# Deformable sampling: where the coefficients are summed, how many spread banks the ring has, and which engine makes the factors of the weights

### What is the reference?

```
d = jnp.arange(-1, 2); dy, dx = jnp.meshgrid(d, d, indexing='ij')
py = row + base[:, 0] + off[..., 0]
px = col + base[:, 1] + off[..., 1]
y0, x0 = jnp.floor(py), jnp.floor(px); ty, tx = py - y0, px - x0
sampled = gather(y0, x0, (1 - ty) * (1 - tx)) + gather(y0, x0 + 1, (1 - ty) * tx) \
        + gather(y0 + 1, x0, ty * (1 - tx)) + gather(y0 + 1, x0 + 1, ty * tx)
out = jnp.einsum('nhwgk,nhwgkc->nhwgc', mask, sampled)
out = out.reshape(n, L, c) @ op_w.T
```

### What does the change do?

A moves from SBUF into two PSUM banks, and the ring of spread banks shrinks from five to three. ScalarE makes the factors max(-o, 0), 1 - |o| and max(o, 0) of both axes in four operations at tap 2; VectorE makes the weights out of them in four multiplications over 864 elements (with a broadcast operand) in place of two or more operations per factor. The nine additions now begin at tap 9 and not at tap 13, and the split waits for all four of ScalarE's copies before its first subtraction.

```diff
-        A = sb(nc, st, "s_A", [P, TPC, GROUPS, WIN5])
+        fac = sb(nc, st, "s_fac", [P, 2, 3, TPC, GK])
-        NB = 5
+        NB = 3
+        p_A = ps(nc, st, "s_A", (P, 2 * CH))
+        A = p_A[:, 0:TPC * GROUPS * WIN5].rearrange("p (t g w) -> p t g w", t=TPC, g=GROUPS)
...
+                def factors(c):
+                    off = OM[:, bass.ds(c * TPC, TPC), 0:2 * GK].rearrange("p t (a k) -> p a t k", a=2)
+                    if not known(c) or c:
+                        act.wait_ge(step, c * STEPS)
+                    act.activation(fac[:, :, 1], off, ACT.Abs).then_inc(sized, 1)
+                    act.activation(fac[:, :, 0], off, ACT.Relu, scale=-1.0)
+                    act.activation(fac[:, :, 2], off, ACT.Relu)
+                    act.wait_ge(sized, c * 2 + 1)
+                    act.activation(fac[:, :, 1], fac[:, :, 1], ACT.Copy, scale=-1.0, bias=1.0).then_inc(sized, 1)
...
+                        if t == 2 and (not known(c) or c + 2 < NCH):
+                            factors(c + 2)
...
-                WEIGHT_STEPS = 17
+                WEIGHT_STEPS = 13
...
-                        dve.scalar_tensor_tensor(MY[:, 2], oy, 0.0, m, ALU.max, ALU.mult)
-                        dve.scalar_tensor_tensor(MY[:, 0], oy, 0.0, m, ALU.min, ALU.mult).then_inc(step, 1)
...
-                            ins = dve.scalar_tensor_tensor(PR[:, r, q], ox, 0.0, MY[:, r], op, ALU.mult)
...
+                        dve.tensor_tensor(MY[:], fac[:, 0],
+                                          m.rearrange("p (o t) k -> p o t k", o=1).to_broadcast([P, 3, TPC, GK]),
+                                          ALU.mult).then_inc(step, 1)
+                    elif k < 4:
+                        if k == 1:
+                            dve.wait_ge(step, b + 1)
+                        q = k - 1
+                        ins = dve.tensor_tensor(
+                            PR[:, q].rearrange("p r t k -> p r (t k)"), MY[:].rearrange("p r t k -> p r (t k)"),
+                            fac[:, 1, q].rearrange("p (o t) k -> p o (t k)", o=1).to_broadcast([P, 3, TPC * GK]),
+                            ALU.mult)
...
-                        dve.tensor_tensor(v, v, w, ALU.subtract if (r == 0) != (q == 0) else ALU.add)\
-                           .then_inc(coef, 1)
+                        dve.tensor_tensor(v, v, w, ALU.add).then_inc(coef, 1)
...
                 def split_rest(c):
+                    dve.wait_ge(high, c * TPC + TPC)
                     for t in range(TPC):
-                        dve.wait_ge(high, c * TPC + t + 1)
...
-                    b = (t - NB) % WIN5
+                    b = t - NB if t >= NB else max(u for u in range(WIN5) if u % NB == t)
```

More of the change, by code:

```diff
@@ L349, in sample_fast @@
         step = sem(nc, st, "s_step")
+        sized = sem(nc, st, "s_sized")
         coef = sem(nc, st, "s_coef")
@@ L365, in sample_fast @@
         resid = sem(nc, st, "s_resid")
-        STEPS = 5
+        STEPS = 2
         def known(c):
@@ L389, in _ @@
             def _(sp):
-                sp.dma_start(A[:].rearrange("p t g w -> p (t g w)")[:, 0:P], d["c_ident"]).then_inc(w_in, 16)
+                sp.dma_start(prod_a[0][:, 0:P], d["c_ident"]).then_inc(w_in, 16)
                 sp.dma_start(opT[:], d["op_wT"]).then_inc(w_in, 16)
@@ L398, in _ @@
                 nc.gpsimd.memset(zero[:], 0.0).then_inc(zeroed, 1)
-                pool.wait_ge(cast, 2)
-                nc.gpsimd.memset(A[:], 0.0).then_inc(cleared, 1)
                 def chunk(c, j, n):
@@ L436, in _ @@
                 act.wait_ge(zeroed, 1)
-                act.activation(ident[:], A[:].rearrange("p t g w -> p (t g w)")[:, 0:P], ACT.Copy)\
+                act.activation(ident[:], prod_a[0][:, 0:P], ACT.Copy)\
                    .then_inc(cast, 1)
@@ L451, in take_high, with clear @@
                                        ACT.Copy).then_inc(high, 1)
+                def clear():
+                    act.activation(p_A[:, 0:TPC * GROUPS * WIN5],
+                                   zero[:].to_broadcast([P, TPC * GROUPS * WIN5]), ACT.Copy)\
+                       .then_inc(cleared, 1)
                 def take_mid(c):
@@ L455, in take_mid @@
                     act.activation(parts[:, :, :, 1], rest[:], ACT.Copy).then_inc(mid, 1)
-                    act.activation(A[:].rearrange("p t g w -> p (t g w)"),
-                                   zero[:].to_broadcast([P, TPC * GROUPS * WIN5]), ACT.Copy)\
-                       .then_inc(cleared, 1)
+                    clear()
                 def store_rows(c, j, r):
@@ L485, in chunk @@
                                .then_inc(widened, 1)
+                factors(0)
+                factors(1)
+                clear()
                 take_high(0)
@@ L494, in _ @@
             def _(dve):
-                flat = "p r t k -> p r (t k)"
-                WEIGHT_STEPS = 17
+                WEIGHT_STEPS = 13
                 def weights(c, k):
-                    om = OM[:, bass.ds(c * TPC, TPC), :]
-                    oy, ox, m = om[:, :, 0:GK], om[:, :, GK:2 * GK], om[:, :, 2 * GK:3 * GK]
+                    m = OM[:, bass.ds(c * TPC, TPC), 2 * GK:3 * GK]
                     b = c * STEPS
                     if k == 0:
-                        dve.scalar_tensor_tensor(MY[:, 2], oy, 0.0, m, ALU.max, ALU.mult)
-                        dve.scalar_tensor_tensor(MY[:, 0], oy, 0.0, m, ALU.min, ALU.mult).then_inc(step, 1)
[L509 to L520, removed]
-                            ins = dve.scalar_tensor_tensor(PR[:, r, q], ox, 0.0, MY[:, r], op, ALU.mult)
-                        if k == 5:
-                            ins.then_inc(step, 1)
[L524 to L532, removed]
-                    else:
[L535 to L538, removed]
@@ new lines, in weights @@
+                        dve.wait_ge(sized, c * 2 + 2)
+                        dve.tensor_tensor(MY[:], fac[:, 0],
[9 more added lines that the diff above has]
+                            ALU.mult)
+                        if q == 2:
+                            ins.then_inc(step, 1)
+                    else:
+                        i = k - 4
+                        q, r = i // 3, i % 3
+                        v = A.rearrange("p t g (a b) -> p (t g) a b", a=5)[:, :, r:r + 3, q:q + 3]
+                        w = PR[:, q, r].rearrange("p t (g a b) -> p (t g) a b", a=3, b=3)
@@ L541, in weights @@
                         else:
+                            dve.wait_ge(step, b + 2)
                             dve.wait_ge(cleared, c + 1)
-                        dve.tensor_tensor(v, v, w, ALU.subtract if (r == 0) != (q == 0) else ALU.add)\
-                           .then_inc(coef, 1)
+                        dve.tensor_tensor(v, v, w, ALU.add).then_inc(coef, 1)
                 def split_rest(c):
+                    dve.wait_ge(high, c * TPC + TPC)
                     for t in range(TPC):
-                        dve.wait_ge(high, c * TPC + t + 1)
                         dve.tensor_tensor(rest[:, t].rearrange("p q (g b) -> p q g b", b=5),
```

### What did one profiled run look like?

How to read it: one execution, slowest core, us unless ns; L and a number is a source line. 1 busy time by engine, 2 the same in 40 slices (tenths; PEclk the granted TensorE clock), 3 DMA queues, 4 the chain that set the end, 5 groups by cost and what they waited for, 6 DMA issues and landing times. The chain is left out here.

```text
span 1756.2 us, 43238 instructions
## 1 busy us (share of the span) xinstructions
PE 1296.4 (74%) x13859; PEld 830.3 (47%) x13860; DVE 1166.6 (66%) x2500; ACT 724.6 (41%) x1954; POOL 646.8 (37%) x679
## 2 busy tenths in 40 slices
PE   4863777777777796588879788788522349999984
PEld 2541223232232242256656566533522339999972
DVE  5998999999999961266757576646644514444434
ACT  1202232232222224255545455568323227777760
POOL 2002666666666780000000000000377745555550
PEclk9985999999999998689999899989555569999995
DMA  2000000000000000000000000000411112222229
GB/s 105 0 0 10 1 1 0 0 0 0 0 0 0 0 1 5 23 3 4 4 3 4 3 4 3 4 2 0 173 54 53 60 49 66 67 67 68 65 56 287
DMA packets 56949, 54.71 MB, mean 31 GB/s; under 512 B 10335, under 2 KB 48735, under 8 KB 56439
## 3 DMA queue, kind: packets, MB, share of 16 engines
q1 hardware_dynamic: 46071, 31.12, 6.2%
q0 software_dynamic: 8448, 17.58, 3.0%
q10 hardware_dynamic: 2304, 4.20, 0.7%
HBM read 29.93 MB, written 23.00 MB: 30 GB/s over the span
## 5 line engine op out<-in xcount | busy, mean ns | idle before, releaser
L646 PE MATMUL s_pout<-s_pa,s_opT 128*128 128x512 f32 x288 | 162.8, 648 | 66.5 <-DVE s_pa L575 66.5
L418 POOL TENSOR_TENSOR s_acc<-s_acc,s_pb 128x512 f32<-128x512 f32 x112 | 156.8, 1400 | 119.3 <-DVE s_pb L575 118.9
L2064 ACT ACTIVATE e_hT<-e_ph,e_b 128x128 f32<-128x128 f32 x544 | 155.5, 369 | 75.9 <-PE e_ph L2021 75.3
L1701 POOL MEMSET m_total<- 128x8 f32 x1 | 0.1, 110 | 496.3 <-POOLq L1466 496.3
L427 POOL TENSOR_TENSOR s_pc<-s_wide,VP 128x512 f32<-128x512 f32 x112 | 170.6, 1523 | 28.1 <-ACT s_wide L484 26.2
L1305 ACT ACTIVATE a_E<-a_E,a_nm 128x96 f32<-128x96 f32 x512 | 142.7, 361 | 70.1 <-DVE a_nm L1381 70.0
L484 ACT ACTIVATE s_wide<-s_pbc 128x512 f32<-128x512 f32 x112 | 66.3, 592 | 253.7 <-PE s_pbc L635 251.5
L635 PE MATMUL s_pbc<-s_AT,s_sel 120*128 120x512 bf16 x400 | 137.3, 392 | 26.3 <-DVE s_pb L575 24.8
L2032 PE MATMUL e_py<-e_w,e_hT 128*128 x1088 | 148.9, 280 | 1.6 <-ACT e_hT L2064 1.1
L2021 PE MATMUL e_ph<-e_xT,e_w1s 128*128 128x128 f32 x1088 | 147.3, 279 | 1.5 <-DVE e_w1s L2093 0.4
L2002 POOL DMA_INDIRECT picks<-e_yw,e_rows x136 | 134.8, 991 | 22.6 <-POOL e_tick L2000 18.4
(11 more groups left out here) (221 smaller groups left out, 2597.7 us busy)
## 6 DMA issues: line engine op xcount, KB each, us to landing
e_rows<-slots SPq DMA_DIRECT2D x136, 66.0 KB, 1.8
c_y<-picks SPq DMA_DIRECT2D x32, 256.0 KB, 4.5
X<-in_x SPq DMA_DIRECT2D x8, 512.0 KB, 8.4
e_w<-in_w SPq DMA_DIRECT2D x2, 2048.0 KB, 12.3
out<-c_o ACTq DMA_DIRECT2D x16, 256.0 KB, 3.8
picks<-e_yw,e_rows POOLq DMA_INDIRECT x136, 2.3
slots<-m_pay,m_pos POOLq DMA_INDIRECT x128, 2.3
m_pad<-in_c_pad SPq DMA_DIRECT2D x1, 1056.0 KB, 4.8
```

The costliest lines, as they stand in the source:

```text
L418: nc.gpsimd.tensor_tensor(acc[j][:], before, prod_b[b % 3][:], ALU.add)\
L646: pe.matmul(p_out[j][:], opT[:], prod_a[a % 3][:], start=(a == 0), stop=False)\
L2064: ins = act.activation(hT[j % 2][:, q, :], p_h[j % 2][:, q * P:(q + 1) * P], ACT.Gelu, bias=b1[:, bass.ds(e, 1), q:q + 1].rearrange("p o h ...
```

### What were the times without the change?

| what | value |
|---|---|
| median time, unprofiled | 1760.39 us |
| profiled execution: its own time, its span | 1758.08 us, 1756.2 us |
| sampling stage in the span | about 130 to 650 us |
| distance of the clears of A (L457), from 195.99 to 616.78 us, 13 chunks | 32.4 us a chunk |
| VectorE's lines that make the weights (L507 to L531) | 163.2 us in all |
| VectorE, additions into A (L543) | 109.1 us, x144 |
| VectorE, multiplications (L575) | 195.1 us, 0.68 us each, x288 |
| VectorE, split (L549), 64 operations | 36.4 us, median 359 ns, longest 1259 ns |
| mean granted TensorE clock over the span | 0.881 |

### Faster or slower?

The edit saved 2.9% of the run time.

The changed kernel takes 1708.85 us (median of 8 runs, 1705.78 to 1712.56), the kernel before 1758.55 us beside it (8 runs). The ratio is 0.9712, 95% interval 0.9696 to 0.9728: 2.9% faster. The profiled execution took 1707.77 us, its span is 1705.9 us.

The account below looks back on a forecast made before the run. VectorE was taken to pace sampling at 32.4 us a chunk: 7.9 less work leaves 24.5, plus 2 for waits gives 26.5. Saving 83 us over 14 chunks, some 3 more, less 1, gave 1675 us, between 1645 and 1715.

Parts of the forecast that it names:

- VectorE sets the pace, and part of its time is GpSimd holding it up: Sampling stage: VectorE busy 120.30 of 121.00 us, PE 92.46; its longer operations were taken as held up by GpSimd.
- The weights save 4.2 us a chunk: Weights in sampling: seven lines at 10.2 us a chunk become four operations of 1.5 us each, 6.0 a chunk.
- The additions into A take 0.44 us with A in PSUM: Nine additions into A per chunk: from 757 ns on average to 0.44 us each, 2.8 us saved.
- The split's subtractions: Subtractions of the split on VectorE: about 0.9 us a chunk saved.
- The ring and the bunched work add 2 us: TensorE only three taps ahead, VectorE's extra work bunched at taps 5 to 8: 2 us added, 26.5 a chunk.
- The border: Between two chunks: the first spread waits for the last multiplication; no size of its own given.
- the engines taking turns: Within a chunk: the limits of VectorE and TensorE (about 22 us) alternate; covered by the 2 us added.
- 14 chunks save 5.9 us each: The 14 chunks that make weights: 5.9 us less in each, 83 us.
- the term for the start: Weights ahead of the first chunk: some 3 us more saved, with 1 kept for waits at the start.
- The strongest way to the other side: Additions 0.76 us, large operations 1.89, waits adding 5.4: chunk grows 2.8, kernel 1800 us; slower by over 0.3% had 0.06.

### Why was the prediction right in direction and too low in time?

The forecast was 1675 us between 1645 and 1715; measured were 1708.85 us. The main cause of the gain is that VectorE, which paced the sampling, has 8.6 us less to do in each chunk of 32.4 us. The main cause of a chunk's being only 4.0 us shorter is the ring of three spread banks, the PSUM banks that TensorE fills with a tap's coefficients and VectorE or ScalarE reads: a spread waits until its bank is read, and VectorE then waits for the spread. With a fourth bank the chunk falls from 28.3 to 25.9 us and the kernel to 1671.44 us, at nearly the same work of VectorE (23.8 us a chunk after 23.6). That gives back 2.4 of the 4.6 us that were lost. To make room for that bank the coefficients A were squeezed into one bank with overlapping windows: the sums are others, the additions still take 455 ns.

- *VectorE sets the pace, and part of its time is GpSimd holding it up.* Right. With GpSimd's operations cut from 512 to 32 columns, which leaves its sums incomplete, and VectorE's untouched in the kernel before, VectorE's work fell from 32.2 to 22.8 us a chunk and the kernel took 1628.54 us in one run.
- *The weights save 4.2 us a chunk, at 1.5 us for a large operation.* Right in sum: 10.75 to 6.14 us. The operations are 1.05 us (with the mask) and 1.73 us (the other three), 1.55 in the mean. But the figure belongs to the order of work in this kernel: with A back in SBUF and five banks, the operation with the mask took 2.12 us and the saving was 4.0 us.
- *The additions into A take 0.44 us with A in PSUM, 2.8 us saved.* Right: 454 ns, 3.1 us a chunk. The split's subtractions gave 1.25 us where 0.9 was forecast, and its last subtraction another 0.65 us, which was not foreseen (1.07 us, before 1.72): in the chunk at 337 us GpSimd executes only in the first 0.26 us of it. The falls add up to 9.6 us and that of the engine's busy time is 8.6, mostly because neighbouring instructions overlap, and there are fewer of them (446 in place of 541 in twelve chunks). The work left is 23.6 us, forecast 24.5.
- *The ring and the bunched work add 2 us.* This is the term that was mis-sized: VectorE's idle time is 4.8 us, of which 3.9 are waits for a spread, 0.5 for ScalarE's copy before the split's last subtraction and 0.3 for GpSimd. The border was named, and the engines taking turns too, but not counted out. The border alone is 1.4 us, by the distance of the last but one and the last but two residual additions (the prediction took them for the last two): 22.42 us with three banks, 21.00 with five, and 21.00 again when only the last tap of a chunk, tap 24, got a bank of its own. That bank made a chunk 1.15 us shorter (kernel 1690.15 us); a ring of four (four banks in turn up to tap 15, three from there on) took another 1.27 us, and with it went TensorE's stand of 1.8 us behind two large operations in a row. Of the 2.1 us that remain idle, 1.46 are one wait at tap 23, which is there with three, four and five banks (1.46, 1.46 and, with A in SBUF, 1.28 us), so it isn't the ring's: TensorE is then busy with two sums of 1.02 us each, which fall due together at tap 22. With A in PSUM, three banks and the old weights, whose additions keep VectorE at work up to tap 21, it is not there (no wait of VectorE is longer than 0.7 us); later additions or spreads ahead of the sums were not tried.
- *14 chunks save 5.9 us each, and the start some 3, less 1 for waits.* Twelve distances in the loop gave 4.03 us each, 48.3 in all. The first residual addition came 4.3 us earlier, but that includes the first chunk and more than half of the second: the first multiplication came 1.6 us later (162.69 after 161.06 us), so the term for the start had the wrong sign. VectorE stands there for ScalarE's four factor operations (7.85 us of waiting after 5.43) and 3.26 us for the clear of A, which ScalarE does behind the next four. The last chunks lost 2.05 us, in which TensorE sets the pace and the border's wait is on the path: 50.5 us together. A loss there was not in the sum.
- *The strongest way to the other side* asked for additions that stay long, large operations at 1.89 us and 5.4 us of waits. The additions took 0.45 us and the large operations 1.55; only the waits came near, with 4.8 us.

Each half of the change alone was worth less than 2%: the new weights with A in SBUF and five banks 1728.24 us, A in PSUM and three banks with the old weights 1724.24 us.

### What carries over to other kernels?

An engine that reads as 99% busy may be held inside its instructions: compare the shortest and the mean duration of one shape before counting its work, and ask which other engine was reading at the time. When an engine that paces a loop is relieved, the next limit is how far its neighbours can run ahead; a buffer that is given up to relieve it must be counted in waits of both engines, phase by phase, not as a lump. If the number of steps does not divide by the ring, look at the two steps next to each other at the loop's border: here a single bank for the last step gave 1.1% of the kernel (1690.15 us against 1708.85).

### What did the runs show of the hardware?

How long GpSimd holds VectorE depends on when the two meet, so a shorter ring made VectorE's own work shorter: with the same instructions and A in SBUF, five banks gave 28.6 us of work and 1.3 us of idle time a chunk, three banks 26.0 and 3.3, and the three banks were faster by 0.6 us a chunk (1721.85 us against 1728.24). In the kernel before, of the additions into A that the timeline of twelve chunks shows one by one, the 36 that start while GpSimd stands idle take 0.44 to 0.45 us and the 50 that start while it executes 0.74 to 1.41 us. An operation on 864 elements took 1.05, 1.52 or 2.14 us within the changed kernel, and the mask's operation moved from 1.05 to 2.12 us with nothing but the ring's length changed.
